# One round of ones for two heads, with VectorE adding the last key tiles to GpSimd's sum

**Profile.** The page is one execution under the profiler, slowest core; times in us unless marked ns, Lnnn a source line. Parts: engine busy times, 40 slices in busy tenths (PEclk is TensorE's granted clock), DMA queues, the critical chain, the costliest instruction groups (busy, mean ns, idle before and its releaser), DMA issues. The chain is left out here.

```text
span 4511.5 us, 76126 instructions
## 1 busy us (share of the span) xinstructions
PE 4336.1 (96%) x21176; PEld 2642.4 (59%) x21176; DVE 3097.0 (69%) x5330; ACT 3096.7 (69%) x6476; POOL 3426.1 (76%) x1793
## 2 busy tenths in 40 slices
PE   6869999999999999999999999999999969999998
PEld 4546666666566666666665666666666535444566
DVE  4457888788788888887887888888878622522222
ACT  1328988899889888988998898889989823100111
POOL 1318999999989989998999899899989930287011
PEclk9979999999999999999999999999999979999999
DMA  4221111010110101100111111011111022232464
GB/s 146 93 86 37 44 46 35 21 43 23 23 40 21 26 21 39 27 22 21 43 23 24 39 22 25 21 39 27 34 34 41 19 70 66 76 120 83 164 181 105
DMA packets 235842, 233.37 MB, mean 52 GB/s; under 512 B 138045, under 2 KB 138045, under 8 KB 234880
## 3 DMA queue, kind: packets, MB, share of 16 engines
q1 hardware_dynamic: 209744, 186.73, 14.6%
q0 software_dynamic: 14848, 17.12, 1.7%
q10 hardware_dynamic: 10800, 24.25, 1.5%
HBM read 132.17 MB, written 86.07 MB: 48 GB/s over the span
## 5 line engine op out<-in xcount | busy, mean ns | idle before, releaser
L648 POOL TENSOR_TENSOR pool_sum<-pool_sum,probs 128x1024 f32<-128x1024 f32 x1152 | 2745.9, 2384 | 107.1 <-ACT probs L717 0.9
L717 ACT ACTIVATE probs<-ps_s 128x512 f32<-128x512 f32 x4096 | 2127.4, 610 | 302.4 <-PE ps_s L758 287.8
L844 DVE TENSOR_REDUCE chunk_max<-ps_max 128x1 f32<-128x512 f32 x3072 | 1927.1, 683 | 457.6 <-PE ps_max L743 449.7
L743 PE MATMUL ps_max<-k_ext,q_ext 96*128 96x512 f32 x4096 | 1764.7, 433 | 44.2 <-ACT unused L692 22.4
L758 PE MATMUL ps_s<-q_ext,k_ext 98*128 98x512 f32 x4096 | 1643.3, 402 | 1.2 <-ACT probs L717 1.0
L743 PEld LDWEIGHTS ps_max<-k_ext,q_ext 96*128 96x128 f32 x4096 | 1265.9, 309 | 644.9 <-ACT unused L692 441.3
L766 PE MATMUL ps_acc<-probs,v_ext 128*32 128x512 f32 x8192 | 991.0, 602 | 1.0 <-ACT probs L717 1.0
L758 PEld LDWEIGHTS ps_s<-q_ext,k_ext 98*128 98x128 f32 x4096 | 795.1, 194 | 22.7 <-ACT probs L717 12.6
L842 DVE TENSOR_REDUCE chunk_max<-ps_max 128x1 f32<-128x1024 f32 x512 | 622.5, 1216 | 21.0 <-PE ps_max L743 20.4
L692 ACT ACTIVATE unused<-ps_max,first_bias 128x1024 f32<-128x1024 f32 x512 | 570.6, 1115 | 20.0 <-ACT first_bias L688 2.0
L766 PEld LDWEIGHTS ps_acc<-probs,v_ext 128*32 128x32 f32 x8192 | 214.9, 110 | 497.5 <-issue 496.2
(11 more groups left out here) (176 smaller groups left out, 2943.6 us busy)
## 6 DMA issues: line engine op xcount, KB each, us to landing
acc_parts<-acc_copy SPq DMA_DIRECT2D x512, 64.0 KB, 2.0
q_ext<-q_part SPq DMA_DIRECT2D x384, 64.0 KB, 1.9
q_part<-early SPq DMA_DIRECT2D x16, 1024.0 KB, 5.6
x_ring<-x SPq DMA_DIRECT2D x64, 256.0 KB, 2.7
wg<-in_L_ffn_w_gate_dram SPq DMA_DIRECT2D x16, 704.0 KB, 5.2
wu<-in_L_ffn_w_up_dram SPq DMA_DIRECT2D x16, 704.0 KB, 7.4
xg<-blank SPq DMA_DIRECT2D x16, 529.0 KB, 3.2
slot_rows<-xg SPq DMA_DIRECT2D x16, 529.0 KB, 3.9
```

The lines of the kernel that those rows point to most:

```text
L648: pool.tensor_tensor(pool_sum[n][:, :], before[:, :], probs[POOL_FIRST + i][:, :], ALU.add).then_inc(pool_step, 1)
L717: act.activation(probs[j][:, m * BLK:(m + 1) * BLK], ps_s[:, place_of(kt, first), :], ACT.Exp, scale=SCALE).then_inc(exp_done, 1)
L743: pe.matmul(ps_max[:, i % 4, :], q_ext[n][0:QROWS, :].rearrange("r (p j) -> r p j", j=TPB)[:, :, j], k_ext[0:QROWS, part * BLK:(part + 1) ...
L844: ve.tensor_reduce(chunk_max[n][:, t, part - 1:part], ps_max[:, i % 4, :], AX.X, ALU.max).then_inc(max_done, 1)
```

**Timings so far.**

| what | value |
|---|---|
| time, median of 3 runs | 4512.67 us (4509.13 to 4515.82) |
| the profiled execution: its time, and its span | 4513.36 us, 4511.5 us |
| PE busy | 4336.1 us (96%) |
| VectorE (DVE) busy | 3097.0 us (69%) |
| ScalarE (ACT) busy | 3096.7 us (69%) |
| GpSimd (POOL) busy | 3426.1 us (76%) |
| adds of Pool to `pool_sum` (L648) | 1152 of 2384 ns and 128 of 2389 ns |

**Reference program.**

```python
q = q * cos + _rotate_half(q) * sin
k = k * cos + _rotate_half(k) * sin
scores = jnp.matmul(q, jnp.swapaxes(k, -1, -2)) * hd ** (-0.5)
attn = jax.nn.softmax(scores, axis=-1)      # [1, 16, 4096, 4096]
out = jnp.matmul(attn, v)
out = out.transpose(0, 2, 1, 3).reshape(B, T, E)
return out @ w_out
```

**Modification.** The last two key tiles (`probs[15]`) no longer go to the round of ones by themselves: VectorE adds them to Pool's sum in place (`fold`), in step 3 of the next unit, once Pool's ten adds of that unit are done. `pool_sum` has four buffers, one for each head of a turn, in place of two. The round of ones then has four moving halves, two of each of two heads, and is made in every second unit; so are the copy by ScalarE and the move by DMA, with one `sum_copy` in place of two. The events that the missing round gave to the semaphores are given by the score and the exponential of the tile ahead of its place. ScalarE waits for `fold` before it writes `probs[15]` again.

```diff
+FOLD_STEP = 3
...
-        pool_sum = [sb(f"pool_sum{n}", [P, 2 * BLK]) for n in range(2)]
+        pool_sum = [sb(f"pool_sum{n}", [P, 2 * BLK]) for n in range(HPI)]
...
-        sum_copy = [sb(f"sum_copy{n}", [P, BLK]) for n in range(2)]
+        sum_copy = sb("sum_copy", [P, BLK])
...
-                if not first:
-                    move_sums(before, 1 - n, turn_before, sum_event(u - 1) + 1)
+                if not first and s % 2 == 0:
+                    move_sums((s - 2) % HPI, turn_before, sum_event(u - 1) + 1)
...
-                    before = probs[POOL_FIRST] if i == 1 else pool_sum[n]
-                    pool.tensor_tensor(pool_sum[n][:, :], before[:, :], probs[POOL_FIRST + i][:, :], ALU.add).then_inc(pool_step, 1)
+                    before = probs[POOL_FIRST] if i == 1 else pool_sum[v]
+                    pool.tensor_tensor(pool_sum[v][:, :], before[:, :], probs[POOL_FIRST + i][:, :], ALU.add).then_inc(pool_step, 1)
...
+                    if j == PAIRS - 1 and not first:
+                        act.wait_ge(folded, u)
...
-                        if kt == SUM_AT and not first:
-                            copy_sums(u - 1, 1 - n, sum_event(u - 1), SUM_PLACE, group)
+                        if kt == SUM_AT and s % 2 == 0 and not first:
+                            fresh = s % HPI == 2 and not (isinstance(b, int) and b == 0 and s < 2 * HPI)
+                            copy_sums(b * (H // 2) + s // 2 - 1, sum_event(u - 1), SUM_PLACE, b * TURNS + s // HPI if fresh else None)
                         act.wait_ge(s_done, event(u, kt, first) + 1)
                         act.activation(probs[j][:, m * BLK:(m + 1) * BLK], ps_s[:, place_of(kt, first), :],
-                                       ACT.Exp, scale=SCALE).then_inc(exp_done, 1)
+                                       ACT.Exp, scale=SCALE).then_inc(exp_done, 2 if s % 2 and kt == SUM_AT - 1 else 1)
...
-            def add_weights(u, n, at, place):
+            def add_weights(u, v, at, place):
 
                 pe.wait_ge(exp_done, at - RING + 1)
-                pe.wait_ge(pool_step, (u + 1) * POOL_STEPS)
-                halves = [probs[kt // 2][:, (kt % 2) * BLK:(kt % 2 + 1) * BLK] for kt in range(2 * POOL_LAST + 2, KT)]
-                halves += [pool_sum[n][:, m * BLK:(m + 1) * BLK] for m in range(2)]
-                for i, moving in enumerate(halves):
-                    c = i % 4
-                    last = pe.matmul(ps_s[HD * c:HD * (c + 1), place, :], v_ext[:, 0, HD:2 * HD], moving,
-                                     start=(i < 4), stop=(i >= len(halves) - 4))
+                pe.wait_ge(folded, u + 1)
+                for c in range(4):
+                    moving = pool_sum[v + c // 2][:, (c % 2) * BLK:(c % 2 + 1) * BLK]
+                    last = pe.matmul(ps_s[HD * c:HD * (c + 1), place, :], v_ext[:, 0, HD:2 * HD], moving, start=True, stop=True)
                 last.then_inc(s_done, 1)
...
-                    if j == SUM_VISIT and not first:
-                        add_weights(u - 1, 1 - n, sum_event(u - 1), SUM_PLACE)
+                    if j == SUM_VISIT and s % 2 == 0 and not first:
+                        add_weights(u - 1, (s - 2) % HPI, sum_event(u - 1), SUM_PLACE)
...
+            def fold(u, v):
+
+                ve.wait_ge(exp_done, event(u, KT - 1, isinstance(u, int) and u == 0) + 1)
+                ve.wait_ge(pool_step, (u + 1) * POOL_STEPS)
+                ve.tensor_tensor(pool_sum[v][:, :], pool_sum[v][:, :], probs[PAIRS - 1][:, :], ALU.add).then_inc(folded, 1)
...
                             split_maxima(u + 1, 1 - n, free)
+                    if j == FOLD_STEP and not first:
+                        fold(u - 1, (s - 1) % HPI)
                     if s in O_UNITS and not (isinstance(b, int) and b == 0):
                         if j == O_STEP:
...
+            fold(UNITS - 1, HPI - 1)
```

**Outcome.** The edit cost 11.0% of the run time.

The kernel with the change took 5010.74 us (5009.31 to 5012.17, 4 runs) against 4513.05 us: a ratio of 1.1104, with a 95% interval of 1.1088 to 1.112. The profiled execution took 5012.17 us, with a span of 5010.3 us.

A forecast was written before the change was run, and what follows sets the result against it. TensorE bounded units at 25.7 us; a new loop through Pool and VectorE's add was to make them 29.3 us: 3.6 us over some 126 units, 455 us, plus perhaps 20, giving 4985 us, range 4840 to 5070.

The forecast's parts named there:

- The loop's terms: Attention unit: Pool's ten adds 24.4 us, scaling 0.3, VectorE's add 1.2, maximum to Pool's next add 3.39; 29.3 us against 25.7.
- a small term that was put too high: The 28 units that read a projected tile behind VectorE's add may pay 0.7 us more each, 20 us.
- The step that failed: Rounds of ones on TensorE: dropping 64 of 128 saves 58 us, hidden inside the longer unit.
- 4457 us: Strongest rival: Pool's sum ends before VectorE's step 3, the add hides, 58 us return nearly whole; faster was given 0.06.

**Why the direction and the size were right, and where the prediction failed.**

The main cause of the 11% is a loop that the change closes. VectorE works in order, and its new add waits for the last of Pool's ten adds in front of a maximum over 1024 elements (1024-wide below) that Pool's next sum depends on: ScalarE makes a bias of that maximum (first bias), sums the first two chunks of keys with it (row sum), and only then makes the exponential that Pool's first add reads. Before, Pool ended its sum late and nobody stood for it for long (20 us of TensorE and 26 of ScalarE in the whole kernel); now nearly every unit waits for Pool's end and Pool waits for what follows. Pool's idle time before its first add rose from 152 to 650 us, both with 61 us ahead of the first unit, and VectorE stood 357 us for Pool in 122 of 128 units. The runs part the loss per unit (127 units). With neither add nor wait the kernel took 4509.6 us. The wait with an add of 16 columns took 4876.1 us, 2.89 us more a unit. The whole change took 5010.7 us, another 1.06 us more, and the add had grown by 1.05 us. The add and its wait alone, with the old round for every head, took 5013.2 us, so the shared round has no part in the loss.

The times alone do not tell this loop from a price of VectorE's standing in itself. The trace does: more than 3 us lie between Pool's last add of a sum and its first of the next in 126 of 127 cases (19 before the change), and in the unit that was read each link of the path begins as the one ahead of it ends. No run made Pool's adds shorter or longer, which would test the loop from its other end.

Point by point:

- **The loop's terms.** The prediction put a unit at 24.4 us of Pool's adds, 0.3 of scaling, 1.2 for VectorE's add and 3.39 from the maximum to Pool's next add: 29.3 us, and 0.7 us more in the 28 units that read a projected tile. Measured: 29.63 us. The add was 1.225 us. In the unit that was read the maximum started at 2010.24 and Pool at 2013.49, 3.25 us. Pool's idle time between sums was 4.6 us a unit in the mean (650 less the 61 ahead of the first unit, over 127), as the terms gave; the rest of a unit, Pool's work, came to 25.0 us where 24.7 were counted. By the starts of the add the 28 units with a projected tile took 29.92 us in the mean and the other 99 took 29.55: 0.4 us more in place of 0.7. So the sum was short by 0.3 us of Pool's work in a unit, and a small term that was put too high took back part of it.
- **The step that failed: that 58 us of TensorE were saved and only hidden.** The prediction said that TensorE bounds the units, and that 4457 us would come if Pool ended in time for the add. With the shared round alone the kernel took 4509.6 us, a ratio of 0.9992 (0.9982 to 1.0001). In step 9 TensorE was not the only bound: the row sum behind the maximum of step 8, which VectorE starts only after `split_maxima`, ends at nearly the same time as the round of ones. In the units that were read a round of 0.90 us taken away brings 0.16 us, and TensorE then stands 0.62 us for the row sum. A TensorE that is busy to 96% hid that: the round filled a wait. Even 64 times 0.16 us, 10 us, did not show in the kernel's time; where the rest went was not read.
- **VectorE had no free place.** The prediction counted the add's time only as a link of the loop. Without any wait for Pool the add still cost 239 us in step 3 (4748.5 against 4509.6) and 151 us in step 5 (4660.3). In front of a 1024-wide maximum it holds up the row sum and with it the bank that TensorE needs next; TensorE stood 2.96 us behind such an add. With the full add moved to step 7, where Pool has ended, the kernel took 5000.9 us, nearly as long as with the add in step 3, with no wait for Pool but for the last two sums (42 us). That is no second proof of the loop: there an add of 2.4 us beside Pool's holds up TensorE by itself, and that the two totals agree is chance as far as the runs show. In step 4, behind one maximum, it took 4763.5 us. So no place that was tried brings the old time back, and the prices of wait and work do not add up: 366 and 239 us alone, 501 together.
- **The add and Pool's adds hinder each other.** In the change itself Pool stands idle during the add, so the add takes 1225 ns. In the kernel with the unwaited add in step 3 both ran together: the add took up to 3261 ns, and Pool's up to 3417 in place of 2384. The Trainium skill, "SBUF — State Buffer", section "Who interferes with whom", says that a VectorE instruction with two inputs in SBUF contends with a GpSimd instruction that reads SBUF, that the shared port pair is an exclusive lock, and that the order of issue decides who blocks. The trace agrees: 3261 is the undisturbed 1225 and most of one Pool add, and Pool's longest exceeds its usual time by most of one VectorE add. By that rule an add on VectorE goes undisturbed only where Pool stands idle.
- **The clock.** In the unit of the change that was read (from 2009 us) TensorE stops for 3.62 us and then works at half clock, which three stretches of that unit show:

```profile
2007.00:2013.00 6.00, 2.38 (x20) 0.52 (x18) 3.90 (x5) 2.28 (x6) 2.24 (x2) 0.90 0.08 19
2013.00:2018.60 5.60, 5.60 (x13) 4.45 (x14) 4.52 (x12) 3.48 (x7) 4.95 (x3) 0.50 0.01 3
2018.60:2035.00 16.40, 16.40 (x96) 9.64 (x96) 14.18 (x22) 14.61 (x32) 15.93 (x7) 1.00 0.07 14
```

  The columns are the stretch, the busy time of PE, PEld, DVE, ACT and POOL, the granted clock, the share of DMA and GB/s. For 5.6 us behind the stop the clock is 0.50, the 1.2 GHz level, and 1.00 later; Pool is nearly always busy in that stretch, so in this unit of the change the slow matmuls are hidden behind Pool. Pool's second add began at 2015.94, right behind the first, and the exponential it needed had ended at 2015.71, so this was close. In the kernel with the add in step 7, where Pool is not what is waited for, 13 matmuls took 5.6 us at half clock after such a stop. Between 1000 and 3000 us of the span the mean granted clock is 0.99 before the change, 0.94 with it and 0.92 with the add in step 7; with two levels, that is about 12% and 16% of the stretch at half clock in the last two. No run takes the clock's part away by itself, so its share of the time stays open.

What is also open: how the 151 us of the unwaited add in step 5 divide into its place and its 1.9 us beside Pool.

**What to carry to other kernels.**

An engine that works in order must not be given a wait for a slower engine's end in front of something that this slower engine needs for its next start: follow the new wait from the waiter through everything behind it in its stream, and if the path comes back to the engine waited for, the period of a unit is the sum of that path, however much idle time each engine has (here 29.63 us, with no engine busy for more than 89% of the span). Before work is taken off an engine that is busy to 96%, ask what stands ready at the moment that work ends: if a wait would have ended there too, the work was filling it, and only the difference comes back (here 0.16 us of 0.90). Idle time of VectorE spread over a unit is no room for a 1.2 us instruction if each maximum behind it is awaited at once.

**What the runs showed of the hardware that was not expected.**

- A VectorE add of two inputs in SBUF (128x1024, float32) takes 1.22 us alone and, in the kernel with the unwaited add in step 3, up to 3.26 us beside GpSimd's adds, which themselves go from 2.38 to as much as 3.42 us.
- A stop of TensorE of 3 to 3.6 us was followed by 5.6 us at half clock in the two units that were read, one of the change and one of the kernel with the add in step 7, with products 0.43 us apart instead of 0.235. Not every stop was followed at once: behind one of 2.96 us, in the kernel with the unwaited add in step 3, the next 5.6 us had a mean granted clock of 0.70, with the first products at full clock. The Trainium skill, "TensorE: Matmul & The Clock Gate", section "What's actually happening", has the array throttled to half its clock by default and freed by activity; the granted clocks of 0.50 and 1.00 agree with the half and the full clock.
